# A vision tower's rotary swap: two transfers a slot for keys and queries together, in place of four

**Trace summary.** One profiled execution on the slowest core, in us unless ns is written; L12 is line 12 of the kernel. 1 busy time (PEld: TensorE's weight loads), 2 busy tenths in 40 slices (PEclk: granted clock), 3 DMA queues, 4 the chain that ended last, 5 costly groups with the idle time before them and its releaser, 6 DMA issues. The chain is left out here.

```text
span 650.0 us, 17602 instructions
## 1 busy us (share of the span) xinstructions
PE 587.3 (90%) x5991; PEld 426.1 (66%) x6055; DVE 489.9 (75%) x783; ACT 436.0 (67%) x692; POOL 439.5 (68%) x432
## 2 busy tenths in 40 slices
PE   2799967999998889899868999999999999999997
PEld 1355524666665566666546787887878788787885
DVE  3432226877777567878459999999999999999995
ACT  0065563656556446655557788889888888988895
POOL 0011115978776637677217798998989899998996
PEclk9999997999999969999979999999999999999999
DMA  8978812211111111212030000000000000000000
GB/s 202 241 201 218 221 30 77 78 67 62 65 65 52 54 52 51 71 59 77 3 95 36 1 14 2 1 13 2 12 0 12 0 0 12 0 12 0 12 1 12
DMA packets 19480, 35.48 MB, mean 55 GB/s; under 512 B 3325, under 2 KB 12669, under 8 KB 19421
## 3 DMA queue, kind: packets, MB, share of 16 engines
q1 hardware_dynamic: 18016, 31.65, 16.3%
q10 hardware_dynamic: 1404, 2.98, 1.8%
HBM read 20.17 MB, written 1.61 MB: 34 GB/s over the span
## 5 line engine op out<-in xcount | busy, mean ns | idle before, releaser
L1250 POOL TENSOR_TENSOR hidden<-act_out 128x392 f32<-128x392 f32 x256 | 275.9, 1094 | 53.8 <-ACT act_out L1208 47.9
L1208 ACT ACTIVATE act_out<-scaled,vec 128x784 f32<-128x784 f32 x256 | 237.7, 946 | 47.7 <-DVE scaled L1145 24.5
L1145 DVE TENSOR_TENSOR scaled<-psum,scales 128x784 f32<-128x784 f32 x256 | 243.6, 968 | 15.0 <-PE psum L1081 9.3
L1100 PE MATMUL psum<-hidden,w_sb 128*128 128x392 f32 x384 | 157.0, 491 | 0.0
L1079 PE MATMUL psum<-f_hi,w_hi 128*128 (+1 forms) x256 | 144.2, 563 | 2.7 <-DVE f_lo L1136 2.2
L1081 PE MATMUL psum<-f_hi,w_lo 128*128 (+1 forms) x256 | 87.8, 343 | 0.0
L1080 PE MATMUL psum<-f_lo,w_hi 128*128 (+1 forms) x256 | 87.6, 342 | 0.0
L1100 PEld LDWEIGHTS psum<-hidden,w_sb 128*128 128x128 f32 x384 | 70.3, 188 | 0.8
L1079 PEld LDWEIGHTS psum<-f_hi,w_hi 128*128 128x128 f32 x256 | 49.0, 191 | 30.0 <-DVE f_lo L1136 2.3
L369 PE MATMUL psum<-patch,conv_w 120*128 120x392 f32 x128 | 54.6, 564 | 15.0 <-DVE conv_w L305 13.7
L859 DVE TENSOR_TENSOR crossed<-psum,const 128x392 f32<-128x392 f32 x64 | 35.8, 559 | 40.1 <-PE psum L581 34.6
(11 more groups left out here) (151 smaller groups left out, 1190.9 us busy)
## 6 DMA issues: line engine op xcount, KB each, us to landing
turned<-crossed SPq DMA_DIRECT2D x128, 98.0 KB, 2.0
patch<-in_patches SPq DMA_DIRECT2D x28, 367.5 KB, 4.4
shifts<-in_shifted_w SPq DMA_DIRECT2D x4, 600.0 KB, 12.9
scales<-in_w SPq DMA_DIRECT2D x8, 256.0 KB, 4.8
w_sb<-in_w SPq DMA_DIRECT2D x8, 256.0 KB, 5.7
out<-result SPq DMA_DIRECT2D x8, 196.0 KB, 1.9
patch<-in_patches ACTq DMA_DIRECT2D x4, 367.5 KB, 13.3
scales<-in_w_qkv ACTq DMA_DIRECT2D x1, 768.0 KB, 22.9
```

What stands on the lines that cost most here:

```text
L1100: pe.matmul(to, w2_sb[:, c, :], hidden[:, c % HIDDEN, :], start=(c == 0), stop=False).then_inc(down_done, 1)
L1145: nc.vector.tensor_tensor(scaled[:, c % DEPTH, :].rearrange("p (i t) -> p i t", i=2), psum[:, c % DEPTH, 0:T].unsqueeze(1).broadcast_to([1 ...
L1208: nc.scalar.activation(act_out[:, c % DEPTH, :], scaled[:, c % DEPTH, :], ACT.Gelu, bias=vec[:, V_B1 + c:V_B1 + c + 1]).then_inc(gelu_done, 1)
L1250: nc.gpsimd.tensor_tensor(hidden[:, c % HIDDEN, :], act_out[:, c % DEPTH, 0:T], act_out[:, c % DEPTH, T:2 * T], ALU.add).then_inc(hidden_d ...
```

**Timings so far.**

- time, median of 3 runs: 659.16 us (656.11 to 659.55)
- profiled execution, own time: 651.77 us
- its span: 650.0 us
- TensorE matmul, whole span: 587.3 us, 90%
- VectorE, whole span: 489.9 us, 75%
- ScalarE, whole span: 436.0 us, 67%
- GpSimd, whole span: 439.5 us, 68%
- stretch 100 to 312 us: TensorE, VectorE, ScalarE, GpSimd: 188.50, 155.66, 120.78, 151.44 of 212.00 us
- swap transfers, `turned<-crossed`: 128, of 98.0 KB each

**Computes.**

```python
def apply_rope(x):
    ...
    cos, sin = (jnp.cos(freqs), jnp.sin(freqs))
    x1 = x[..., ::2]
    x2 = x[..., 1::2]
    rot = jnp.stack((-x2, x1), axis=-1).reshape(x.shape)
    return x * cos + rot * sin
...
q = apply_rope(q)
k = apply_rope(k)
attn = jnp.einsum('bhnd,bhmd->bhnm', q, k) * scale
```

**Change tried.** One semaphore stands for the arrival of keys and queries, and SyncE waits for both products of a slot before it issues two transfers, one for each parity of the partition, that carry both sides. Each moves 64 partitions of 2 x 392 values where one of before moved 64 partitions of 392. GpSimd's two additions wait for the same count of arrivals.

```diff
-            turned_in = [sem(f"turned_in{i}") for i in range(2)]
+            turned_in = sem("turned_in")
...
                     pool.wait_ge(straight_done[side], n + 1)
-                    pool.wait_ge(turned_in[side], 32 * n + 32)
+                    pool.wait_ge(turned_in, 32 * n + 32)
...
-                def turn(g, j, side):
-                    n = PAIRS * g + j
-                    sp.wait_ge(crossed_done[side], n + 1)
+                def turn(g, j):
+                    n = PAIRS * g + j
+                    sp.wait_ge(crossed_done[K], n + 1)
+                    sp.wait_ge(crossed_done[Q], n + 1)
                     for e in range(2):
-                        sp.dma_start(turned[e::2, side, :], crossed[1 - e::2, side, :]).then_inc(turned_in[side], 16)
+                        sp.dma_start(turned[e::2, :, :], crossed[1 - e::2, :, :]).then_inc(turned_in, 16)
 
                 with sp.Fori(0, GROUPS) as g:
                     for j in range(PAIRS):
-                        turn(g, j, K)
-                        turn(g, j, Q)
+                        turn(g, j)
```

**Forecast.** The prediction took the attention-stage loop through the queries' sum as often last: 0.9 us more per slot, exposed in some 12 of 32 slots, is 11 us, giving 669 us, range 658 to 684.

**After the run.** The kernel now needs 3.4% more time.

The changed kernel took 677.17 us (median of 4 runs, 672.54 to 681.65), the kernel before 657.63 us beside it: a ratio of 1.0339 with a 95% interval of 1.0292 to 1.0385. Run again later it took 681.34 us against 657.22, a ratio of 1.0413 (1.0344 to 1.0482). It is slower by about 20 to 24 us. The profiled execution has a span of 673.5 us, where that of before had 650.0.

The account below looks back on a forecast made before the run.

Parts of the forecast that it names:

- lengthened path of the queries: Attention stage, crossed queries through swap and GpSimd's additions to scores: 0.9 us more per slot, exposed in some 12 of 32.
- keys held for queries: Attention-stage swap: keys, today about 1 us ahead, wait for the queries' product; both 1.02 us additions follow the later landing.
- What a slot loses: Attention slot, queries' product end to their sum's end: 3.96 us before, 4.9 after, so 0.9 us more.
- doubled bytes: Swap transfers in the attention stage: twice the bytes add an estimated 0.25 us to a landing of 2.0.
- where transfers land late: Attention slot that took 4.93 us, landings up to 3.6: a late landing kept would make 6.0, about 1 more.
- How much of it TensorE sees: Attention stage: queries' path exposed in some 12 of 32 slots at 0.9 us, 11 us; other TensorE work or idle hides the rest.
- Keys over 1 us later: Keys' sum in the attention stage comes over 1 us later, which ScalarE mostly has room for.
- 64 issues removed: Transfer queue: 64 of 128 issues go, 0.6 us each, on a queue whose engine has nothing else to do.
- The other way the time could end: Swap: if transfers impede each other, half would land at 2.0 everywhere, near 654 us; chance of over 0.5% faster 0.11.

**Why the time came out above the prediction, in its direction.**

**What was forecast.** The prediction gave 669 us, about 11 us slower; measured were 677.17 us in the first set of runs and 681.34 in a second, 20 to 24 us slower. The direction and the lengthened path of the queries held; the size was too small, as the sum had no term for TensorE's clock.

**The main cause: keys held for queries.** The united transfers carry both sides, so none is issued before VectorE has multiplied the queries, about 1 us after the keys. Both sides land together, and GpSimd's two additions of 1.0 us, of which the first used to run while the queries were still under way, stand one behind the other after that. With the wait put alone into the kernel before, its four transfers left as they were, the kernel took 695.85 us against 656.9: the wait costs 39 us where all four issues, 2.38 us of SyncE's queue, stand behind the queries' product.

**What a slot loses: right.** The prediction put the time from the end of the queries' product to the end of their sum at 4.9 us, 0.9 more than before. A quiet slot after the change shows 4.82, and over all 32 slots the queries' sum starts 0.76 us later on average (4.25 us after their product, 3.49 before). For the doubled bytes it put in 0.25 us; the median landing went from 2.0 to 2.2. It also expected 6.0 where transfers land late; three neighbouring slots took 6.3 to 6.8.

**How much of it TensorE sees: the idle near, the whole too small.** The prediction took the queries' path as exposed in 12 of 32 slots and priced each at 0.9 us, 11 us. In the attention stage TensorE's idle time grew by 10.1 us, and its scores waited for the rounded queries 21.0 us in 16 slots, from 6.4 us in nine. So that wait alone grew by 14.6 us, and the idle time came near 11 us in part by chance: TensorE's wait for VectorE's remainder of the softmax values fell from 10.6 to 6.6 us meanwhile.

The idle time is where the sum stopped, and that is the step that failed: 11 us of idle was taken for the whole loss. TensorE's busy time in that stage rose by another 8.6 us, for the same products, since its granted clock fell from 0.96 to 0.92. After one wait of 2.50 us for the queries the granted clock went from 1.00 to 0.53 and 0.50 for 6.5 us, and products of 0.33 us took 0.53. Five more products a slot, set into the wait for the queries, brought the clock of the stage back to 0.96 and the time down to 672.62 us, while the same products made the kernel before longer, 661.99 against 657.22. (The interval of the 672.62 overlaps that of the first set of runs, so the size of this gain is rough.) The Trainium skill, "TensorE: Matmul & The Clock Gate", Part 1, says that a gate lets the array run at 1.2 or 2.4 GHz by how busy TensorE has recently been. This trace agrees: the granted clock behind the wait is half of that ahead of it, and a product takes 0.53 us in place of 0.33.

**Keys over 1 us later, taken as mostly harmless: not settled.** ScalarE's wait for the keys' sum doubled to 51.6 us and VectorE's rose from 3.8 to 20.8. With two buffers for each tile of the swap VectorE waited for no sum at all, and the scores still waited 20.3 us for the queries. The kernel took 675.0 us, with a ratio to the kernel before of 1.0214 (1.0101 to 1.0326) where the changed kernel had 1.0339 and 1.0413. So the loss doesn't go away with this wait, but some of it may.

**64 issues removed, without a price: incomplete.** The prediction gave no gain for them, on a queue whose engine has nothing else to do. Once all issues wait for the queries, four take 2.38 us and two 1.10, and fewer of them are worth much: with the wait alone and four transfers the queries' sum began 5.06 us after their product, with two united transfers 4.25, and the time was 14.5 to 18.7 us lower. So the change is a loss of 39 us of which uniting the transfers gives back somewhat under half.

**The other way the time could end: half seen.** The prediction said that late landings might come from transfers standing in each other's way, and that fewer of them would bring the time to 654 us. With the wait in place two transfers did better than four, but by less than the wait cost.

**Outside the attention stage.** In the first stage and after the attention the profiled run is also longer, by 2.3 and 2.5 us, where the change has no instruction; the granted clock is 0.95 there in place of 0.99, and 0.98 in place of 0.99. These microseconds vary from one execution to another: the changed kernel with VectorE's two products for the swap put first went through both as fast as the kernel before, at 0.99: its first such product began at 100.19 us (100.32 in the kernel before), and 339.6 us were left behind its last sum of queries (339.9). Its attention stage still had a clock of 0.92, so the fall there doesn't hang on this.

**Left open.** How much of the 20 to 24 us goes over VectorE's wait for the keys' sum, and what delays the transfers that land late.

**What to carry to other kernels.**

Before two transfers are united, look at when each one's data are ready and what runs on the first while the second is under way; here two issues were saved in a slot and the keys' head start was lost, and the loss was larger. Where a change lets TensorE wait for longer, price the wait and then the products after it at the lower clock: here the second was nearly as large as the first. When two things are merged, take the wait apart from the merging on the chip, since the two can have opposite signs, as here: 39 us lost, and 14.5 to 18.7 given back.

**What the runs showed of the hardware that was not expected.**

Doubling a swap inside the chip's own memory from 98 to 196 KB moved its median landing from 2.0 to 2.2 us. Four such transfers that all waited for the queries often landed late: with the wait alone put into the kernel before, the queries' sum began over 5 us after their product in 18 of 32 slots, where a quiet slot of that kernel took 3.99; with two united transfers that happened in 7 of 32. What delays the last packets is not settled. In one of the late slots of the kernel with four transfers single packets trickle in for about 1 us after the rest, in a stretch that also holds one transfer of instructions, but a quiet slot of the changed kernel holds one too. No run separated the two.

One wait of 2.50 us on TensorE was followed by 6.5 us at about half the granted clock (0.53 and 0.50, after 1.00). Over the attention stage the clock was 0.96 in the kernel before, 0.92 in the changed one and 0.88 with the wait and four transfers, as the scores' wait grew from 6.4 to 21.0 and 28.6 us.
